# Query and key projections with both parts of x in one matmul, their halves summed on VectorE, and half-size splits where feed-forward passes meet

### Which function is being tuned?

```python
def _L0_attn_ref(x, W_Q, W_K, W_V, W_O, b_Q, b_K, b_V, b_O):
    q = jnp.einsum('bpd,hde->bphe', x, W_Q) + b_Q
    k = jnp.einsum('bpd,hde->bphe', x, W_K) + b_K
    v = jnp.einsum('bpd,hde->bphe', x, W_V) + b_V
    scores = jnp.einsum('bqhe,bkhe->bhqk', q, k) / ATTN_SCALE
    scores = jnp.where(causal, scores, IGNORE)
    attn = jax.nn.softmax(scores, axis=-1)
    z = jnp.einsum('bkhe,bhqk->bqhe', v, attn)
    return jnp.einsum('bqhe,hed->bqd', z, W_O) + b_O

def _L0_ffn_ref(x, w1, w2, w3):
    x1 = _bitlinear(x, w1)
    x2 = _bitlinear(x, w2)
    hidden = jax.nn.sigmoid(x1) * x2
    return _bitlinear(hidden, w3)

x = _layernorm(x + _L0_attn_ref(x, ...), axis=-1)
x = _layernorm(x + _L0_xattn_ref(x, ctx_2048, ctx_2048, ...), axis=-1)
x = _layernorm(x + _L0_ffn_ref(x, ...), axis=-1)
```

### What does the change do?

The high and low parts of x lie side by side in one tile `x_both`, [128, slot, chunk, part, 256]. In a projection of Q or K each chunk is now two matmuls: the weights' high part by both parts of x at once (512 columns, into both halves of the PSUM bank), and the weights' low part by x's high part (256 columns, into the first half). So the bank holds two halves that have to be added: ScalarE copies the second half with the bias to SBUF (`q_part`, `k_part`), VectorE adds the first half to it (`q_all`, `k_all`, now 256 columns), ScalarE copies that to the high part, and VectorE subtracts to get the low part. Before, ScalarE wrote `q_all` or `k_all` (128 columns) and the high part straight from PSUM, and VectorE the low part. The order of these in ScalarE's and VectorE's streams moves as the diff shows. At the feed-forward borders the splits of the transposed rows go in halves of 512 columns in place of 1024, and the first matmuls wait for the halves of chunks 0 and 1, the following for those of 2 and 3. A one-column Sigmoid stands ahead of each feed-forward pass on ScalarE. In the diff semaphore names, the matching first splits ahead of the loops and the renamed reads of V's projection are left out; their line numbers are those of the kernel before and after.

```diff
@@ -151,12 +151,13 @@
         w_hi = sb("w_hi", [P, UNITS, 512], F32R, phase_a)
         w_lo = sb("w_lo", [P, UNITS, 512], F32R, phase_a)
         x_raw = sb("x_raw", [P, 2, CH * SEQ], F32, phase_a)
-        x_hi = sb("x_hi", [P, 2, CH, SEQ], F32R, phase_a)
-        x_lo = sb("x_lo", [P, 2, CH, SEQ], F32R, phase_a)
-        q_all = sb("q_all", [P, P], F32, phase_a)
+        q_part = sb("q_part", [P, SEQ], F32, phase_a)
+        k_part = sb("k_part", [P, SEQ], F32, phase_a)
+        x_both = sb("x_both", [P, 2, CH, 2, SEQ], F32R, phase_a)
+        q_all = sb("q_all", [P, SEQ], F32, phase_a)
         q_hi = sb("q_hi", [P, P], F32R, phase_a)
         q_lo = sb("q_lo", [P, P], F32R, phase_a)
-        k_all = sb("k_all", [P, P], F32, phase_a)
+        k_all = sb("k_all", [P, SEQ], F32, phase_a)
         k_hi = sb("k_hi", [P, SEQ], F32R, phase_a)
         k_lo = sb("k_lo", [P, SEQ], F32R, phase_a)
         v_hi = sb("v_hi", [P, 2, GH * DH], F32R, phase_a)
...
@@ -411,13 +413,12 @@
                 pool.wait_ge(s_xdma[b.slot], (PAIRS * b.hg + b.half + 1) * 16)
                 if not b.start:
                     pool.wait_ge(s_k, after(GH * (b.all - 1)))
-                hi = x_hi[:, b.slot, :, :].rearrange("p c n -> p (c n)")
+                hi, lo = (x_both[:, b.slot, :, i, :] for i in range(2))
+                raw = x_raw[:, b.slot, :].rearrange("p (c n) -> p c n", c=CH)
                 pool.nop(nofuse=True)
-                nc.gpsimd.tensor_copy(hi, x_raw[:, b.slot, :]).then_inc(s_xhi, 1)
+                nc.gpsimd.tensor_copy(hi, raw).then_inc(s_xhi, 1)
                 pool.wait_ge(s_xhi, after(b.all + 1))
-                nc.gpsimd.tensor_tensor(out=x_lo[:, b.slot, :, :].rearrange("p c n -> p (c n)"),
-                                        in0=x_raw[:, b.slot, :], in1=hi.bitcast(F32),
-                                        op=ALU.subtract).then_inc(s_x, 1)
+                nc.gpsimd.tensor_tensor(out=lo, in0=raw, in1=hi.bitcast(F32), op=ALU.subtract).then_inc(s_x, 1)
 
             def add_bo(b):
@@ -521,8 +522,10 @@
                 u = unit_qk(kind, h)
                 for c in range(CH):
                     w = [x[:, u, c * DH:(c + 1) * DH] for x in (w_hi, w_lo)]
-                    x = [x[:, b.slot, c, :] for x in (x_hi, x_lo)]
-                    mm = mm3(ps[:, 0:SEQ], w, x, c == 0, c == CH - 1)
+                    pe.matmul(ps[:, :], w[0], x_both[:, b.slot, c, :, :].rearrange("p i n -> p (i n)"), start=c == 0,
+                              stop=False, skip_group_check=True)
+                    mm = pe.matmul(ps[:, 0:SEQ], w[1], x_both[:, b.slot, c, 0, :], start=False, stop=c == CH - 1,
+                                   skip_group_check=True)
                 mm.then_inc(done, 1)
 
             def queries_keys(b, h, part):
...
@@ -549,7 +552,7 @@
                 n = GH * b.all + h
 
                 pe.wait_ge(s_klo, after(n + 1))
-                pe.matmul(ps_s[:, 0:P], q_all[:, :], k_all[:, :], start=True, stop=False, skip_group_check=True)
+                pe.matmul(ps_s[:, 0:P], q_all[:, 0:P], k_all[:, 0:P], start=True, stop=False, skip_group_check=True)
                 mm3(ps_s[:, P:KEYS], (q_hi[:, :], q_lo[:, :]), (k_hi[:, :], k_lo[:, :]), False, True
                     ).then_inc(s_scores, 1)
@@ -804,10 +807,10 @@
                     pe.wait_ge(s_fw, after(3 * f + 2))
                 if f >= 2:
                     pe.wait_ge(s_hid, after(FC * p + f - 1))
-                else:
-                    pe.wait_ge(s_xtlo, after(2 * p + 2 * BATCH + 2))
                 for m in range(2):
                     for c in range(CH):
+                        if f == 0 and m == 0 and c % 2 == 0:
+                            pe.wait_ge(s_x2lo, after(4 * p + 2 + c // 2 + 1))
                         w = f_w[:, 3 * f + m, c * P:(c + 1) * P]
                         for i, x in enumerate((xt2_hi, xt2_lo)):
                             mm = pe.matmul(bank[f % 2 * 2 + m].rearrange("p (j n) -> p j n", j=2), w, x[:, :, c, :],
@@ -866,16 +869,21 @@
                         act.wait_ge(s_k, after(hg * STEPS - GH + (0 if u < UNIT_V else u // 2 - 2) + 1))
                 nc.scalar.copy(w_hi[:, u, :], w_raw[:, u % RING, :]).then_inc(s_whi, 1)
 
+            def qk_part(b, h, part):
+                n = GH * b.all + h
+                act.wait_ge(s_k if part else s_q, after(n + 1))
+
+                act.nop(nofuse=True)
+                nc.scalar.activation((k_part if part else q_part)[:, :], (ps_k if part else ps_q)[:, SEQ:2 * SEQ],
+                                     ACT.Identity, bias=bias_of(b, part, h)).then_inc(s_kpart if part else s_qpart, 1)
+
             def qk_hi(b, h, part):
                 n = GH * b.all + h
-                act.wait_ge(s_k if part else s_q, after(n + 1))
-
-                act.nop(nofuse=True)
-                ps, all_ap, hi_ap = (ps_k[:, 0:SEQ], k_all, k_hi) if part else (ps_q[:, P:SEQ], q_all, q_hi)
-                nc.scalar.activation(all_ap[:, :], (ps_k if part else ps_q)[:, 0:P], ACT.Identity,
-                                     bias=bias_of(b, part, h))
-                nc.scalar.activation(hi_ap[:, :], ps, ACT.Identity, bias=bias_of(b, part, h)
-                                     ).then_inc(s_khi if part else s_qhi, 1)
+                act.wait_ge(s_kall if part else s_qall, after(n + 1))
+                if part:
+                    nc.scalar.copy(k_hi[:, :], k_all[:, :]).then_inc(s_khi, 1)
+                else:
+                    nc.scalar.copy(q_hi[:, :], q_all[:, P:SEQ]).then_inc(s_qhi, 1)
 
             def v_split(b):
                 act.wait_ge(s_v, after(TPB * b.all + 1))
...
@@ -936,10 +946,12 @@
                         v_split(b)
                     exps(b, h)
                     if more:
-                        qk_hi(*step_after(b, h), 0)
+                        qk_part(*step_after(b, h), 0)
                     if later_step:
                         z_split(*step_before(b, h))
                     if more:
+                        qk_hi(*step_after(b, h), 0)
+                        qk_part(*step_after(b, h), 1)
                         qk_hi(*step_after(b, h), 1)
                     for u in SPLIT_FIRST[h] if b.first else ():
                         split_w(b.hg, u)
@@ -1015,7 +1027,9 @@
             def xt2_split(p, j):
                 act.wait_ge(s_xt, after(2 * p + 2 * BATCH + j + 1))
-                split_banks(xt2_hi[:, j, :, :].rearrange("p (a c) n -> p a (c n)", a=2), 2 - 2 * j, s_xthi)
+                for a in range(2):
+                    nc.scalar.copy(xt2_hi[:, j, 2 * a:2 * a + 2, :].rearrange("p c n -> p (c n)"), bank[2 - 2 * j + a]
+                                   ).then_inc(s_x2hi, 1)
 
             def relu(p, k):
                 act.wait_ge(s_gate, after(4 * p + k + 1))
@@ -1078,6 +1092,7 @@
                 keep_rows(2 * BATCH + j, xn2, j, 0)
 
             def pass_3(p, more):
+                nc.scalar.activation(primer[:, :], ident[:, 0:1], ACT.Sigmoid)
                 for f in range(FC):
                     hidden(p, f)
                     if more and f in (6, 7):
@@ -1101,11 +1116,20 @@
                 nc.vector.scalar_tensor_tensor(out=out_ap, in0=ps, scalar=bias_ap, in1=hi_ap.bitcast(F32),
                                                op0=ALU.add, op1=ALU.subtract).then_inc(done, 1)
 
+            def qk_sum(b, h, part):
+                n = GH * b.all + h
+                dve.wait_ge(s_kpart if part else s_qpart, after(n + 1))
+                dve.nop(nofuse=True)
+                ps = ps_k if part else ps_q
+                nc.vector.tensor_tensor(out=(k_all if part else q_all)[:, :], in0=ps[:, 0:SEQ],
+                                        in1=(k_part if part else q_part)[:, :], op=ALU.add).then_inc(s_kall if part else s_qall, 1)
+
             def qk_lo(b, h, part):
                 n = GH * b.all + h
                 dve.wait_ge(s_khi if part else s_qhi, after(n + 1))
-                low((k_lo if part else q_lo)[:, :], ps_k[:, 0:SEQ] if part else ps_q[:, P:SEQ], bias_of(b, part, h),
-                    (k_hi if part else q_hi)[:, :], s_klo if part else s_qlo)
+                whole, hi, lo, done = (k_all[:, :], k_hi, k_lo, s_klo) if part else (q_all[:, P:SEQ], q_hi, q_lo, s_qlo)
+                nc.vector.tensor_tensor(out=lo[:, :], in0=whole, in1=hi[:, :].bitcast(F32), op=ALU.subtract
+                                        ).then_inc(done, 1)
 
             def v_split(b, tt):
...
@@ -1217,12 +1242,14 @@
                         add_output(b.prev(), h - TPB)
                     normalise(b, h)
                     if more:
-                        qk_lo(*step_after(b, h), 0)
+                        qk_sum(*step_after(b, h), 0)
                     if stats_too and h == GH - 1:
                         row_stats_1(b.prev(), 0)
                     if later_step:
                         z_split(*step_before(b, h))
                     if more:
+                        qk_lo(*step_after(b, h), 0)
```

(49 more changed lines are left out.)

### Where does the old version spend its time?

The page is one execution under the profiler, slowest core; times in us unless marked ns, Lnnn a source line. Parts: engine busy times, 40 slices in busy tenths (PEclk is TensorE's granted clock), DMA queues, the critical chain, the costliest instruction groups (busy, mean ns, idle before and its releaser), DMA issues.

```text
span 2776.2 us, 50734 instructions
## 1 busy us (share of the span) xinstructions
PE 2706.1 (97%) x17138; PEld 2426.0 (87%) x17138; DVE 1534.7 (55%) x4205; ACT 1190.6 (43%) x3725; POOL 357.9 (13%) x266
## 2 busy tenths in 40 slices
PE   8999999999999999999999999989899989999998
PEld 7999999999999899999999999979788867888876
DVE  6445546544554644455655555566677876444444
ACT  5444445444444544444554444435333222332221
POOL 3122120101001010110101010015111100000000
PEclk9999999999999999999999999999899999999999
DMA  4111112000001100001110000013100021000000
GB/s 152 35 51 34 51 42 67 29 19 29 19 29 34 66 29 19 29 19 34 55 40 29 19 29 19 11 65 121 46 25 28 30 70 56 15 15 15 15 15 31
DMA packets 45433, 106.57 MB, mean 38 GB/s; under 512 B 5168, under 2 KB 13616, under 8 KB 45104
## 3 DMA queue, kind: packets, MB, share of 16 engines
q1 hardware_dynamic: 45360, 105.62, 11.5%
HBM read 97.21 MB, written 8.39 MB: 38 GB/s over the span
## 4 chain that ended last, share of the span: by engine, by line
PE 75%; issue 20%; DVE 3%; ACT 1%; POOL 1%; DMA 0%; DVEq 0%; POOLq 0%; ACTq 0%; SPq 0%
PE psum L516 22%; PE psum L517 22%; PE psum L518 22%; PE psum L561 3%; PE psum L552 2%; PE psum L572 2%; PE psum L623 1%; PE psum L728 1%; DVE xv_lo L1250 1%; DVE y_raw L1388 0%; ACT xt_hi L967 0%; DVE xn L1269 0%; POOL rdev L467 0%; DVE bn_raw L1161 0%; ACT gate L1023 0%
## 5 line engine op out<-in xcount | busy, mean ns | idle before, releaser
L516 PE MATMUL psum<-x_hi,w_hi 128*128 128x256 f32 x2048 | 600.1, 293 | 8.5 <-DVE w_lo L1097 8.5
L518 PE MATMUL psum<-x_hi,w_lo 128*128 128x256 f32 x2048 | 581.2, 284 | 0.0
L517 PE MATMUL psum<-x_lo,w_hi 128*128 128x256 f32 x2048 | 579.8, 283 | 1.1 <-issue 1.1
L516 PEld LDWEIGHTS psum<-x_hi,w_hi 128*128 128x128 f32 x2048 | 392.1, 191 | 8.5 <-POOLq L407 8.5
L517 PEld LDWEIGHTS psum<-x_lo,w_hi 128*128 128x128 f32 x2048 | 392.2, 191 | 1.5 <-issue 1.5
L518 PEld LDWEIGHTS psum<-x_hi,w_lo 128*128 128x128 f32 x2048 | 391.1, 191 | 0.0
L1142 DVE TENSOR_TENSOR pt_lo<-psum,pt_hi 128x256 fp32r<-128x256 f32 x256 | 108.7, 424 | 398.1 <-ACT pt_hi L899 398.1
L813 PE MATMUL psum<-xt_hi,f_w 128*128 128x512 f32 x704 | 277.4, 394 | 7.9 <-DVE xt_lo L1250 6.2
L898 ACT COPY pt_all<-psum 128x128 f32<-128x128 f32 x256 | 68.3, 267 | 497.3 <-PE psum L561 497.3
L813 PE MATMUL psum<-xt_lo,f_w 128*128 128x512 f32 x704 | 275.8, 392 | 0.0
L416 POOL CAST x_hi<-x_raw 128x1024 fp32r<-128x1024 f32 x63 | 65.6, 1041 | 1506.4 <-PE psum L518 1501.2
(11 more groups left out here) (161 smaller groups left out, 6413.3 us busy)
## 6 DMA issues: line engine op xcount, KB each, us to landing
x_raw<-in_xT SPq DMA_DIRECT2D x64, 512.0 KB, 3.4
w_raw<-in_w_attn SPq DMA_DIRECT2D x64, 256.0 KB, 2.8
ctx_raw<-in_ctxT SPq DMA_DIRECT2D x32, 512.0 KB, 3.2
w_abs<-in_w_abs SPq DMA_DIRECT2D x64, 132.0 KB, 2.1
f_raw<-in_w_ffn SPq DMA_DIRECT2D x33, 256.0 KB, 2.8
acc<-in_x SPq DMA_DIRECT2D x16, 512.0 KB, 4.8
out<-y SPq DMA_DIRECT2D x32, 256.0 KB, 2.1
wgo_raw<-in_w_gate SPq DMA_DIRECT2D x1, 1024.0 KB, 4.8
```

The costliest lines, as they stand in the source:

```text
L516: pe.matmul(out_ap, lh, rh, start=first, stop=False, skip_group_check=True)
L517: pe.matmul(out_ap, lh, rl, start=False, stop=False, skip_group_check=True)
L518: return pe.matmul(out_ap, ll, rh, start=False, stop=last, skip_group_check=True)
```

### How long did it take before?

| | before |
|---|---|
| median of 3 runs | 2776.37 us (2772.43 to 2776.91) |
| profiled execution's own time | 2778.08 us |
| its span | 2776.2 us |
| PE busy (matmul) | 2706.1 us, 97% |
| PEld busy (weight load) | 2426.0 us, 87% |
| DVE busy | 1534.7 us, 55% |
| ACT busy | 1190.6 us, 43% |
| POOL busy | 357.9 us, 13% |
| mean granted TensorE clock | 0.992 |
| chain that ended last, by engine | PE 75%, issue 20%, DVE 3%, ACT 1%, POOL 1% |

### Faster or slower?

The kernel now needs 2.1% more time.

| | before | after |
|---|---|---|
| median, 6 runs each | 2775.72 us | 2832.36 us (2831.01 to 2834.69) |
| ratio of after to before | | 1.0207, 95% interval 1.0194 to 1.0220 |
| span of the profiled execution | 2776.2 us | 2830.8 us |
| PE busy | 2706.1 us | 2705.3 us |
| PEld busy | 2426.0 us | 2317.8 us |

The change makes the kernel 2.1% slower. The granted clock is the same, so TensorE's clock explains nothing of it. What stands out is VectorE, busy for 294 us more.

The account below looks back on a forecast made before the run. The prediction took attention to be bound by TensorE's gapless matmul stream: 2776.4 - 19.5 (wide matmuls) - 3 (feed-forward halves) + 1 (head-group waits) = 2755 us, between 2747 and 2766.

Parts of the forecast that it names:

- The wide matmul: Q and K projections: one 512-column matmul is a little cheaper than two of 256, about 19.5 us less on TensorE.
- The added work sits off the path: K's split in attention: four operations, about 2.1 us, stay off TensorE's path if their chain is short, ending 0.7 us early.
- The chain's room against the scores: Attention step: K's split ended at 1007.10 and the scores start at 1008.66, so 1.56 us to spare.
- The way to the other side: Attention: busy ScalarE or VectorE delays K's low part 0.2 us in 256 steps, costing 51 us; slower had chance 0.04.
- The feed-forward gain: Feed-forward borders: 3 us taken of TensorE's 6.2 us wait for the low part, next to nothing from the early Sigmoid.
- the Sigmoid's term: Feed-forward passes: the early one-column Sigmoid gives next to nothing.
- The 3 us: Feed-forward borders: splits in halves let the first matmuls start earlier, taking 3 us of a 6.2 us wait.
- 1 us for the borders of head groups: Starts of head groups, where weights are split too: an allowance of 1 us for new waits.

### Why was the prediction wrong?

**The main cause.** The kernel got 56.6 us slower (2775.72 to 2832.36) because VectorE's new subtraction for K's low part reads both its inputs from SBUF, and comes while GpSimd splits the next x: GpSimd starts that at the end of K's projection, works for 3.5 us, and the subtraction follows the same event by about 2 us. The projection that frees a slot of x comes once in a batch, so in 62 of 256 steps the subtraction runs 1.79 us in place of 0.43, the scores come late, and 58 of those steps take 8.20 us in place of 7.047: 58 x 1.155 = 67 us, more than the 31 us that the rest of the change gains (18.6 in the steps, 12.3 behind them). With the sum kept in PSUM, so that the subtraction has one input there, and GpSimd's release as it was, the kernel took 2763.7 us, though its chain is longer. With GpSimd's split released after the subtraction it took 2772.4 us.

The Trainium skill, page "SBUF — State Buffer", section "Who interferes with whom", says it in one line: "A DVE instruction with two SBUF inputs contends with a GpSimd instruction that reads SBUF", and one with a single SBUF input, outside VectorE's two-port performance modes, does not. The traces agree with both: with two SBUF inputs the subtraction takes 1.79 us beside GpSimd and 0.43 away from it, and in the kernel that reads the sum from PSUM it takes 0.43 us beside GpSimd too.

**The wide matmul was priced right.** The prediction took 0.229 us for a matmul of 512 columns against two of 0.119, 19.5 us in all. With the narrow matmuls put back, the kernel with the later GpSimd split took 19.4 us more, and the one that subtracts from PSUM 18.3 more; the change itself took the undisturbed step from 7.120 to 7.047 us (255 x 0.073 = 18.6).

**"The added work sits off the path" was the step that failed.** The prediction put nearly 0.5 us on each of four operations, 2.1 us in all, and had K's low part ready about 0.7 us before the scores. In three steps of four that is what happened: the chain takes 1.90 us, and in the changed kernel's timeline one such subtraction starts at 1028.26, takes 0.42 us and ends 0.85 us before the scores at 1029.53. In the fourth the subtraction alone takes 1.79 us, and the scores wait. The prediction gave the new subtraction, which doesn't read PSUM, the duration of operations that do, and it didn't ask what else was running: the timeline before the change has GpSimd's cast starting at 1005.88 and its subtraction at 1007.00, for 2.38 us, over just the stretch in which the new chain ends. The old subtraction, with one input in PSUM, had run beside GpSimd's cast unharmed: 0.484 us there and 0.484 us away from it. The chain's room against the scores was right; that its last link keeps its length beside GpSimd was not.

**The way to the other side was near in size by luck, and wrong in kind.** As the strongest case against a gain the prediction named K's low part coming late because ScalarE or VectorE was busy with other work, some 0.2 us in all 256 steps, 51 us, and a time of about 2805 us. Measured were about 1.16 us in 58 steps, 67 us, and nothing in most others. The reason was not other work queued on the two engines, but one operation held up while it ran.

**The feed-forward gain was undersized in the Sigmoid's term.** The prediction took 3 us for the half-size splits, out of the 6.2 us that TensorE waited for the low part, and next to nothing for the early Sigmoid. The two together, put into the kernel before, took 10.8 us off. The 3 us were right: with the halves and without the Sigmoid the feed-forward part takes 508.1 us in place of 511.0. The Sigmoid took off another 6.9 us, 0.94 in a pass, because it moves the load of ScalarE's function table, 1.28 us, away from the first sigmoid of a pass, where TensorE waits for the result. In the timeline of the kernel before the load stands after an idle stretch, ended by the matmul whose result the sigmoid needs:

```profile
2390.44 1.28 ACT L1071 ACT_TABLE_LOAD   x1 [5.34 <-PE psum L813]
...
2391.73 0.60 ACT L1071 ACTIVATE sig<-psum 128x512 f32<-128x512 f32 x1
...
2394.65 0.49 PE L826 MATMUL psum<-f_w,hid_hi 128*128 128x512 f32 x1 [0.69 <-DVE hid_lo L1250]
```

and in that of the changed kernel ahead of it, at the start of the pass, around its first matmuls:

```profile
2446.00 1.28 ACT L1095 ACT_TABLE_LOAD   x1
...
2450.49 0.60 ACT L1085 ACTIVATE sig<-psum 128x512 f32<-128x512 f32 x1 [3.00 <-PE psum L816]
...
2453.85 0.39 PE L829 MATMUL psum<-f_w,hid_hi 128*128 128x512 f32 x1
```

In TensorE's waits in the kernel before this was a row of its own, 5.1 us in 7 places for `hid_lo`, which the prediction didn't use; after the change 0.9 us are left of it, and without the early Sigmoid it is 5.1 us again.

**1 us for the borders of head groups was too little.** In the first batch and at the borders, the longer steps are together 21.0 us over the undisturbed length, against 5.1 before, and the shorter ones give back 0.8 us in place of 3.7, so these steps cost some 19 us. With the two subtractions reading from PSUM the excess is still 21.5, so their collision with GpSimd isn't the reason there. In the longest such step, of 11.35 us, VectorE is idle for 2.39 us, behind a weight split and ahead of the low part of the probabilities, with nothing in the profile that releases it:

```profile
999.96 0.42 DVE L1166 TENSOR_TENSOR pt_lo<-psum,pt_hi 128x256 fp32r<-128x256 f32 x1 [2.39 <-issue]
```

It is the same one head group earlier, for 2.66 us. In both places two packets of a DMA queue that the profile lists as instruction start 0.2 to 0.5 us into the idle stretch. That points to instructions being fetched there, but no run tested it, and the cause of these 19 us stays open. They aren't what turned the gain into a loss: the 67 us do that alone.

### What carries over to other kernels?

When a change moves an operand of a VectorE operation from PSUM to SBUF, look up in the trace what GpSimd does at that moment: here a subtraction with both inputs in SBUF went from 0.43 to 1.79 us beside it, and the same one with an input in PSUM stayed at 0.43. If two engines are released by the same event, they meet every time. Here a later release moved the meeting, and GpSimd's bias addition then held up another VectorE operation and made 13 steps 1.0 us longer each, while another place for one operand ended it. And a table load is cheap only where nobody waits: look for it in the timeline of each stage, not only in the rows of the page.

### What did the runs show of the hardware?

- A VectorE subtraction that reads two SBUF tiles is held up for as long as GpSimd's operation goes on, not slowed in proportion: the 128-column one beside GpSimd's cast ended 0.15 us after it (1019.74 against 1019.59). All 62 long ones of 256 columns ended 0.28 to 0.29 us after GpSimd's subtraction, whether they had started 1.49 or 2.06 us before its end. GpSimd's own operation kept its 2.38 us.
- VectorE's scaling of the probabilities, one input and the output in SBUF, was held up too: 1.13 and 1.40 us beside GpSimd's bias addition, where the medians are 0.29 and 0.35 us.
- Matmuls of 256 columns start 0.119 us apart and of 512 columns 0.229 us, so each has about 0.01 us that doesn't go with its columns. Over 2048 pairs that is 18 to 19 us.
- The load of ScalarE's table takes 1.28 us and comes once in each of the first seven of the eight feed-forward passes, with the early Sigmoid and without it.
